# The normalised input of an attention layer transposed by DMAs instead of TensorE

### What does this kernel compute?

```python
def reference(x, w_attn, w_proj, Wr, W1, b1, W2, b2):   # x: (32, 512, 256) f32
    xn = _layernorm(x, axis=-1)
    return x + attention(xn, w_attn, w_proj) + experts(xn, Wr, W1, b1, W2, b2)

def attention(x, w_attn, w_proj):          # 16 heads of 16 channels, ALiBi, causal
    q, k, v = jnp.split(x @ w_attn.T, 3, axis=-1)           # then split into heads
    att = jnp.einsum('bhqd,bhkd->bhqk', q, k) * (1.0 / math.sqrt(D))
    att = jax.nn.softmax(att + where(causal, slopes * rel, -inf), axis=-1)
    y = jnp.einsum('bhqk,bhkd->bhqd', att, v)
    return y.transpose(0, 2, 1, 3).reshape(B, T, C) @ w_proj.T

def experts(x, Wr, W1, b1, W2, b2):        # 8 experts, top 2, capacity 80 per sequence
    probs = jax.nn.softmax(x @ Wr, axis=-1)
    topk_probs, topk_experts = jax.lax.top_k(probs, 2)
    ...                                    # slots by order of the tokens, the rest dropped
    h = jax.nn.relu(buf @ W1 + b1); y = h @ W2 + b2         # per expert
    return (y of each token's slots * keep * topk_probs).sum over the 2 choices
```

### What was edited?

The 16 PE transposes of each batch, the ACT copy and the DVE copy of their results are gone. In their place SP issues eight transposing DMAs per batch, one for each part and each 128 tokens, from `xhl` straight to `xT`. They stand ahead of the store of `xhl`, behind the row DMAs of point 23. GpSimd may overwrite `xhl` once they have landed; the products and the router wait for all eight. The wait that kept PE's transposes of x from overwriting `ps_m` too early moves to the first q/k product and to the last point of a turn.

```diff
+        XT_LOADS = 2 * NT * 16
...
+                def turn_x(b):
+
+                    if not first_batch(b):
+                        sp.wait_ge(v_ready, 2 * b)
+                        apart(sp)
+                    for part in range(2):
+                        sp.wait_ge(xhl_split, 2 * b + part + 1)
+                        apart(sp)
+                        for j in range(NT):
+                            sp.dma_start_transpose(xT[:, part, :, j * P:(j + 1) * P], xhl[:, j, part]).then_inc(xt_in, 16)
...
                     if front:
                         rows_c(i + 1, 0)
                     if norm:
+                        turn_x(i + 2)
                         store_xhl(i + 2)
 
                 load_x(1)
+                turn_x(0)
                 store_xhl(0)
...
                 rows_c(0, 0)
+                turn_x(1)
                 store_xhl(1)
...
                     if not first_batch(b):
-                        pool.wait_ge(t_ready, 2 * b)
+                        pool.wait_ge(xt_in, XT_LOADS * b)
                         pool.wait_ge(xhl_stored, 16 * b)
...
-                def keep_xt(b):
-                    dve.wait_ge(t_ready, 2 * b + 2)
-                    dve.tensor_copy(xT[:, 1], ps_m[:].bitcast(F16).rearrange("p (c t) -> p c t", c=NC)
-                                    ).then_inc(xt_lo, 1)
...
-                def keep_xt(b):
-                    act.wait_ge(t_ready, 2 * b + 1)
-                    act.activation(xT[:, 0], ps_m[:].bitcast(F16).rearrange("p (c t) -> p c t", c=NC), ACT.Copy
-                                   ).then_inc(xt_hi, 1)
...
-                def transpose_x(b, part, has_y):
-
-                    if part:
-                        pe.wait_ge(xt_hi, b + 1)
-                    elif has_y:
-                        pe.wait_ge(p_kept, 2 * (b - 3) + 2)
-                    elif not first_batch(b):
-                        pe.wait_ge(v_kept, 2 * b)
-                    pe.wait_ge(xhl_split, 2 * b + part + 1)
-                    transpose_rows(xhl[:, :, part]).then_inc(t_ready, 1)
...
                 def router(b):
 
-                    pe.wait_ge(xt_hi, b + 1)
-                    pe.wait_ge(xt_lo, b + 1)
+                    pe.wait_ge(xt_in, XT_LOADS * (b + 1))
...
                     if n == 0:
-                        pe.wait_ge(xt_hi, b + 1)
-                        pe.wait_ge(xt_lo, b + 1)
+                        if not first_batch(b):
+                            pe.wait_ge(v_kept, 2 * b)
+                        pe.wait_ge(xt_in, XT_LOADS * (b + 1))
...
-                    if norm and k in X_TURNED_AT:
-                        transpose_x(i + 2, X_TURNED_AT.index(k), not first)
+                    if not first and k == POINTS - 1:
+                        pe.wait_ge(p_kept, 2 * i)
```

More of the change, by code:

```diff
@@ L255, in attention_phase @@
         xhl_stored = sem("xhl_stored")
-        t_ready = sem("t_ready")
-        xt_hi = sem("xt_hi")
-        xt_lo = sem("xt_lo")
+        xt_in = sem("xt_in")
         r_ready = sem("r_ready")
@@ L300, in attention_phase @@
         PROJECT_AT = (17, 19)
-        X_TURNED_AT = (21, 23)
         SUMS_AT = (8, 14, 20, 2)
@@ L613, in evacuate @@
                     if front:
-                        if k == 0:
-                            keep_xt(i + 1)
                         if k - 1 in Q_K_AT:
@@ L667, in _ @@
                     guess(b)
-                    if b == 1:
-                        keep_xt(0)
                     for j in range(NT):
@@ L752, in evacuate @@
                             keep_yt(i - 1)
-                    if norm and k - 1 == X_TURNED_AT[0]:
-                        keep_xt(i + 2)
                     if k in (11, 17, 23):
@@ L767, in _ @@
                     keep_v(0, n)
-                keep_xt(1)
                 act.wait_ge(c_turned, 1)
@@ L968, in turn @@
                         piece(i, k, first, norm, front)
-                transpose_x(0, 0, False)
-                transpose_x(0, 1, False)
                 for n in range(4):
@@ L976, in _ @@
                     values(0, n)
-                transpose_x(1, 0, False)
-                transpose_x(1, 1, False)
                 for pr in range(LEAD):
```

### Where does the old version spend its time?

One profiled execution on the slowest core, in us unless ns is written; L12 is line 12 of the kernel. 1 busy time (PEld: TensorE's weight loads), 2 busy tenths in 40 slices (PEclk: granted clock), 3 DMA queues, 4 the chain that ended last, 5 costly groups with the idle time before them and its releaser, 6 DMA issues. The chain is left out here.

```text
span 2887.0 us, 75344 instructions
## 1 busy us (share of the span) xinstructions
PE 2554.9 (88%) x25476; PEld 1504.8 (52%) x25476; DVE 2008.7 (70%) x6471; ACT 1652.2 (57%) x2455; POOL 601.0 (21%) x935
## 2 busy tenths in 40 slices
PE   2799999999999999999983299999999999999992
PEld 1354544545444444444541166666666666666661
DVE  3899999999999999999995833444444444444432
ACT  1566666666666666666664355555555555555550
POOL 2122221222222222222210000312121212222224
PEclk9899999999999999999996699999999999999996
DMA  2334344343433434344334511333333333333324
GB/s 89 104 115 142 112 140 133 113 144 106 146 122 122 139 111 146 113 134 135 115 99 155 161 44 48 109 104 107 99 110 95 109 101 107 107 106 106 100 77 133
DMA packets 255465, 328.97 MB, mean 114 GB/s; under 512 B 35098, under 2 KB 211786, under 8 KB 255178
## 3 DMA queue, kind: packets, MB, share of 16 engines
q1 hardware_dynamic: 243028, 293.43, 31.5%
q0 software_dynamic: 12288, 33.57, 4.0%
HBM read 204.15 MB, written 121.63 MB: 113 GB/s over the span
## 5 line engine op out<-in xcount | busy, mean ns | idle before, releaser
L566 DVE CUSTOM_DVE_ANT_0 units<-units,mask_q 128x384 f32<-128x384 f32 (+3 forms) x2048 | 950.9, 519 | 43.0 <-PE units L874 37.1
L732 ACT ACTIVATE probs<-units,scales 128x1024 f32<-128x1024 f32 (+1 forms) x768 | 741.9, 967 | 273.5 <-PE units L895 271.5
L1561 PE MATMUL ps_o<-w2s,hs 128*128 128x256 f16 (+1 forms) x4608 | 646.8, 275 | 4.2 <-DVE yo L1461 4.2
L1410 ACT ACTIVATE relu<-ps_h,b1s,scales 128x320 f32<-128x320 f32 x512 | 316.2, 618 | 463.6 <-PE ps_h L1548 452.6
L1452 DVE TENSOR_TENSOR hs<-relu,hs 128x640 f16<-128x640 f32 x256 | 211.2, 825 | 478.9 <-ACT hs L1410 478.9
L1561 PEld LDWEIGHTS ps_o<-w2s,hs 128*128 128x128 f16 (+1 forms) x4608 | 425.9, 101 | 176.3 <-issue 107.3
L1548 PE MATMUL ps_h<-xb,w1s 128*128 128x320 f16 x3072 | 505.3, 301 | 1.1 <-DVE xb L1435 0.7
L1370 POOL DMA_INDIRECT yg<-y_scratch,rows_q x256 | 261.3, 1021 | 1060.7 <-DMA y_scratch<-yo 542.9
L1548 PEld LDWEIGHTS ps_h<-xb,w1s 128*128 128x128 f16 x3072 | 268.8, 98 | 166.7 <-issue 77.9
L909 PE MATMUL ps_y<-probs,v_ones 128*32 128x512 f32 (+3 forms) x4096 | 330.9, 441 | 6.3 <-DVE y_nrm L590 6.3
L1410 ACT ACTIVATE hs<-ps_h,b1s,scales 128x320 f16<-128x320 f32 x512 | 312.0, 609 | 0.0
(11 more groups left out here) (137 smaller groups left out, 2427.0 us busy)
## 6 DMA issues: line engine op xcount, KB each, us to landing
qk_scratch<-qk_rows SPq DMA_DIRECT2D x128, 256.0 KB, 2.3
xg<-xhl_scratch SPq DMA_DIRECT2D x64, 512.0 KB, 3.9
q_st<-qk_scratch SPq DMA_DIRECT2D x256, 96.0 KB, 2.2
k_st<-qk_scratch SPq DMA_DIRECT2D x256, 96.0 KB, 2.2
xin<-x SPq DMA_DIRECT2D x32, 512.0 KB, 4.1
xhl_scratch<-xhl SPq DMA_DIRECT2D x32, 512.0 KB, 2.6
qk_scratch<-qk_rows SPq DMA_DIRECT2D x128, 128.0 KB, 2.0
w_share<-w SPq DMA_DIRECT2D x64, 256.0 KB, 5.0
```

The source lines that it names most:

```text
L566: last = dve.tensor_tensor_reduce(out=tile, in0=tile, in1=mask_q[:, T - n:T], scale=1.0, scalar=-3e38, op0=ALU.add, op1=ALU.max, accum_out ...
L732: act.activation(probs[:, g % 2, 2 * jj:2 * jj + 2, r * T:r * T + size], units[:, S_SLOT[r], :, 0:size], ACT.Exp, scale=sc(S_INV)).then_in ...
L1410: last = act.activation(dst, ps_h[:, k % H_BANKS, 0:GS], ACT.Relu, bias=b1s[:, e, m:m + 1], scale=sc(UP_SC))
L1561: last = pe.matmul(ps_o[0:hi - lo, t, 0:C], hs[:, half, l, k, lo:hi], w2s[:, r, half * MH + k, e], start=(half == 0 and k == 0 and n == 0) ...
```

### How fast was the old version?

| | before |
|---|---|
| median of 3 runs | 2892.72 us |
| profiled execution, its own time | 2888.79 us |
| span of the profiled execution | 2887.0 us |
| PE busy in the span | 2554.9 us (88%) |
| DVE busy | 2008.7 us (70%) |
| ACT busy | 1652.2 us (57%) |
| GpSimd busy | 601.0 us (21%) |
| hardware DMA queue, share of 16 engines | 31.5% |

### Did it help?

Slower: a run takes 9.9% more time than it did.

The kernel after takes 3176.79 us (median of 4 runs, 3175.7 to 3178.92), the kernel before 2891.36 us (median of 4 runs). The ratio is 1.0988 (95% interval 1.0969 to 1.1007): 285.4 us slower, inside the range that was forecast. The profiled execution has a span of 3175.6 us and a granted clock of 0.918 of full speed, against 0.967 before.

A forecast was written before the change was run, and what follows sets the result against it. PE and DVE were taken to share the attention phase's limit. Input 8.9 us late less 0.7 saved gave 8.2 us a turn (254 us over 31 batches), shaded to 7.3 (227 us): 3120 us, between 2960 and 3420.

The forecast's parts named there:

- What limits the phase: Attention phase: PE and DVE share the limit, 1126.42 and 1149.19 us busy of 1210.00.
- The price of a transposing DMA: SP's queue, behind the c_rows row DMAs: each issue estimated at twice a single-row DMA, 1.3 us; eight take 10.4 us.
- The landing: End of the eight transposing DMAs: the last lands 2.6 us after the 10.4 us of issues, at 1144.0, 8.9 us late.
- The credit for work taken away: Attention loop: freeing DVE of a 0.69 us copy per batch saves about 0.7 us a turn.
- The way to the other side: SP's queue: an issue costs at most 0.34 us, the stall is 0.6 us, time about 2880 us; chance of faster 0.05.

### Why was the prediction right in its direction and size, and where its steps missed?

The main cause: SP issues a transposing DMA in 1.29 us, and eight of them hold its in-order queue for 10.28 us in every turn of the attention loop. Before, only 4.1 us passed between that place in the queue and the product that needs `xT`, landing included. PE now waits 8.30 us a turn for the transposed input where it waited 0.81, the row DMAs behind the transposes leave 8.7 us later, and a turn takes 54.62 us instead of 45.44. Twenty-eight such turns are 257 of the 285 us lost (2891.36 to 3176.79 us), and what comes ahead of them adds 23. With four of the eight transposing DMAs left out the kernel took 3010.91 us, and a turn was 1.28 us shorter for each DMA left out.

- **What limits the phase: right.** The prediction held that PE and DVE are both nearly full, so that a stop of PE lengthens the turn. They were busy 93 and 95% of the phase with the clock at 1.00, and no later part of a turn wins any of the 9.18 us back.
- **The price of a transposing DMA: right in size, by luck.** The prediction put it at 1.3 us of the queue, twice a single-row DMA, and it measured 1.29 (1.25 busy). No row of a transposing DMA stood behind the doubling. The loss of 8.2 us a turn that it gave was then shaded to 7.3, because the price might be lower; no measurement stood behind that either, and it put the forecast (3120 us) further below the time.
- **The landing: missed by 1.6 us.** The prediction added 2.6 us to the end of the last issue, 13.0 us in all. A landing counts from the start of an issue: the last of the eight starts 10.28 - 1.25 = 9.03 us after the first and lands 2.4 later, 11.4 us in all. The trace has PE starting 11.50 us after the first issue. The lateness against the old start is 7.43 us, not the 8.9 that the prediction had.
- **The credit for work taken away: missed.** The prediction gave back 0.7 us a turn for DVE's copy. PE reaches its wait 6.24 us after the row DMAs ahead of the transposes begin, against 6.30 before: without the 16 transposes on PE and the copies it was 0.06 us earlier. Ahead of the wait PE is paced by those row DMAs (0.76 us) and by DVE's maxima (0.38 us), not by its own work.
- **The clock: left out.** While PE waits, the granted clock falls from 1.00 to 0.50; the first product takes 2.74 us instead of 1.46, and with the 0.48 us lost right after it that makes 1.27 + 0.48 = 1.75 us a turn. Its worth by itself is less: with PE kept at work through the wait the first product was back at 1.47 us and the kernel took 3160.63 us, only 16 us less.
- **How the errors add up: partly by luck.** The prediction's 8.9 - 0.7 = 8.2 us a turn stand against 7.43 + 1.75 = 9.18 measured. The landing made it too long by 1.5, the credit too short by 0.7 and the missing clock too short by 1.75, so that they partly cancel.
- **The second path: not seen, and it alone costs as much.** The prediction followed the late input alone. The same 10.28 us also delay every DMA that SP has behind them, and among these are row DMAs that PE needs five points after the first product. With the eight transposing DMAs added to the kernel before, which kept its own transposes on PE and used nothing of theirs, the kernel took 3221.6 us: PE started its product on time and then waited 8.90 us for those rows. From the place of the transposes in the queue to PE's work on the rows it took 13.90 us before, 23.04 in the change, and 22.8 on average both in that run and with PE kept at work through the wait. The two waits run side by side and so cost once. The late input is only the wait that PE meets first: with it gone, the rows held PE back by 8.9 of the 9.14 us that the change lost up to there.
- **The way to the other side: it was not near.** It needed an issue of 0.34 us. With plain DMAs of the same bytes at the same place, which leave the transposition out, the queue spent 0.68 us on each and the kernel took 3036.24 us. Even DMAs that cost nothing for being transposing would have lost 145 us there.

### What carries over to other kernels?

When work moves from a compute engine to DMAs, price the queue of the engine that issues them: number of DMAs times issue time, at the place in its list where they stand, against the idle queue time there. Then follow two paths, the data that the new DMAs bring and the older DMAs that now stand behind them; both must have room. Another place in SP's list, or another engine to issue the transposing DMAs, was not tried here, so whether they can be hidden stays open. Work taken off a busy engine gives back nothing where that engine, just ahead of the new wait, was paced by something else.

### What did the runs show of the hardware?

- A transposing DMA of 128 x 256 f16 from SBUF to SBUF holds SP's queue 1.25 us (1.29 from one to the next) and lands 2.4 us after the start of its issue. The Trainium skill, page "VectorE: DVE Perf Modes", section "The three transpose paths", gives 1309 ns for a DMA transpose of 128 x 128 bf16. Here one instruction turns two such blocks; it holds the queue for about that long and lands after 2.4 us.
- Plain DMAs differ twofold in the time they take of the queue, and not by their bytes: 0.34 us for 512 KB from `xhl` to HBM, 0.62 us (0.68 from one to the next) for 64 KB in two pieces of 256 bytes per partition, 0.64 us for a single-row DMA of 2 KB. They differ in pattern and in destination, and no run separates the two.
- Waits of PE of 3.11, 3.69 and 8.30 us all ended with a first product of 2.74 us instead of 1.46, so that product did not get slower with a longer wait. How long the low clock lasted varied all the same. With half of the transposing DMAs, turns of 48.96 and 50.03 us alternate, though the wait (3.1 us) and the first product (2.74 us) are alike: from 3 to 6 us after the start of that product the granted clock was 0.97 in one turn and 0.60 in the next.
